# The node's share of a graph layer's third product made ahead of the edge loop, and five weight loads issued inside it

**Profile.** How to read it: one execution, slowest core, us unless ns; L and a number is a source line. 1 busy time by engine, 2 the same in 40 slices (tenths; PEclk the granted TensorE clock), 3 DMA queues, 4 the chain that set the end, 5 groups by cost and what they waited for, 6 DMA issues and landing times.

```text
span 847.0 us, 13204 instructions
## 1 busy us (share of the span) xinstructions
PE 759.0 (90%) x3637; PEld 566.8 (67%) x3638; DVE 631.3 (75%) x1117; ACT 426.7 (50%) x832; POOL 308.2 (36%) x298
## 2 busy tenths in 40 slices
PE   6889996677899974999999999999999999769996
PEld 5666774343347534888888888888888644737774
DVE  7897789998655424999998999989898326443667
ACT  3444012232252213878878888888887325532340
POOL 2412004334050027775556666656630004321120
PEclk9899999998999995999999999999999989669999
DMA  9522205001300677765555555555541000000001
GB/s 249 180 90 91 99 1 199 1 0 52 110 0 1 215 245 150 158 144 119 117 118 117 115 133 112 124 117 124 112 87 64 12 1 19 0 1 0 0 0 50
DMA packets 41674, 74.71 MB, mean 88 GB/s; under 512 B 12724, under 2 KB 17228, under 8 KB 41263
## 3 DMA queue, kind: packets, MB, share of 16 engines
q0 software_dynamic: 18352, 46.24, 24.0%
q1 hardware_dynamic: 23294, 28.13, 10.3%
HBM read 66.75 MB, written 7.60 MB: 88 GB/s over the span
## 4 chain that ended last, share of the span: by engine, by line
PE 72%; DVE 15%; issue 5%; ACT 4%; POOL 1%; DMA 1%; DVEq 0%; ACTq 0%; SPq 0%; POOLq 0%
PE banks L704 10%; PE banks L959 7%; PE banks L946 7%; PE banks L947 7%; PE banks L948 7%; PE banks L733 4%; PE banks L710 4%; PE banks L975 4%; PE banks L712 3%; PE banks L711 3%; PE banks L924 3%; DVE smx L1234 2%; PE banks L941 2%; PE banks L929 2%; DVE WA L1239 2%
## 5 line engine op out<-in xcount | busy, mean ns | idle before, releaser
L404 POOL DMA_INDIRECT WA<-dst_table,idx_now x68 | 115.5, 1698 | 24.6 <-issue 19.8
L947 PE MATMUL banks<-w_lo,h_hi 128*128 128x512 f32 x272 | 107.5, 395 | 0.0
L946 PE MATMUL banks<-w_hi,h_hi 128*128 128x512 f32 x272 | 107.5, 395 | 0.0
L948 PE MATMUL banks<-w_hi,h_lo 128*128 128x512 f32 x272 | 107.2, 394 | 0.0
L395 POOL DMA_INDIRECT WA<-src_table,idx_now x68 | 72.4, 1065 | 36.9 <-POOL idx_now L391 26.4
L959 PE MATMUL banks<-oh,mB 128*128 x600 | 74.5, 269 | 0.9 <-issue 0.9
L959 PEld LDWEIGHTS banks<-oh,mB 128*128 128x128 f32 x600 | 73.1, 192 | 2.2 <-issue 2.0
L1360 DVE SCALAR_TENSOR_TENSOR mB<-uB,banks 128x512 f32<-128x512 f32 x68 | 46.7, 687 | 26.0 <-ACT uB L611 25.5
L609 ACT ACTIVATE uB<-uB 128x512 f32<-128x512 f32 x68 | 43.1, 634 | 43.4 <-DVE uB L1382 43.4
L948 PEld LDWEIGHTS banks<-w_hi,h_lo 128*128 128x128 f32 x272 | 51.1, 188 | 12.3
L733 PE MATMUL banks<-oh_cnt,oh_src 128*128 128x512 f32 x136 | 51.5, 462 | 8.6 <-DVE oh_cnt L1129 8.6
(11 more groups left out here) (257 smaller groups left out, 1879.0 us busy)
## 6 DMA issues: line engine op xcount, KB each, us to landing
WA<-in_L_gnn_W SPq DMA_DIRECT2D x6, 1024.0 KB, 6.7
eaT<-eaT_dram SPq DMA_DIRECT2D x34, 128.0 KB, 2.1
WA<-in_L_gnn_W POOLq DMA_DIRECT2D x4, 1024.0 KB, 9.8
eaT_dram<-eaT_out SPq DMA_DIRECT2D x3, 1280.0 KB, 4.5
WA<-in_L_gnn_Ws SPq DMA_DIRECT2D x3, 1024.0 KB, 15.7
WA<-in_edge_attr SPq DMA_DIRECT2D x2, 768.0 KB, 10.2
WA<-src_table,idx_now POOLq DMA_INDIRECT x68, 3.5
WA<-dst_table,idx_now POOLq DMA_INDIRECT x68, 4.5
```

The source lines that it names most:

```text
L404: eng.indirect_dma_start(out=G[:, 2 * k + j, :], out_offset=None, in_=dst_table, in_offset=bass.IndirectOffsetOnAxis(ap=idx_now[:, k, 2 + ...
L946: eng.matmul(to, hi, w2_hi[:, c, :], start=False, stop=False)
L947: eng.matmul(to, hi, w2_lo[:, c, :], start=False, stop=False)
L948: mm = eng.matmul(to, lo, w2_hi[:, c, :], start=False, stop=(c == NT - 1))
```

**Starting point.**

- median of 3 runs: 845.2 us (843.17 to 846.17)
- profiled execution, its own time: 848.88 us
- its span in the profile: 847.0 us
- TensorE busy (PE): 759.0 us, 90%
- VectorE (DVE), ScalarE (ACT), GpSimd (POOL) busy: 631.3, 426.7, 308.2 us
- chain that ended last, by engine: PE 72%, DVE 15%, issue 5%, ACT 4%, POOL 1%, DMA 1%
- mean granted TensorE clock: 0.946 of full speed

**Task.**

```python
def mish(x):
    return x * jnp.tanh(jax.nn.softplus(x))

edge_feat = jnp.concatenate([x[src], x[dst], edge_attr], axis=-1)   # 8704 x (512 + 512 + 64)
h = mish(edge_feat @ W1 + b1)
messages = mish(h @ W2 + b2)
agg = jax.ops.segment_sum(messages, dst, num_segments=x.shape[0])
u = mish(jnp.concatenate([x, agg], axis=-1) @ W3 + b3)              # "the third product"
out = u @ W4 + b4
y = x + out                                                          # then a layer norm
```

**Change tried.**

- The node's share of the third product moves from the last steps of the loop to the place right behind the two tables. It is closed in its own bank; VectorE adds the bias and keeps the result in four rows of `brow` that are free by then (`SPARE`). Behind the loop only the share of the sums is made on TensorE, and VectorE adds the kept rows to it.
- Of the six weight loads ahead of the tables only W3's first half stays. The other five go out of SyncE one by one, behind the attribute slices of the first five quads of steps. The slices of the first two groups are loaded ahead of the stores of the tables.
- GpSimd's first gathers are put in another order: three plain gathers first, then the adding gathers of groups 0 and 1 directly behind each other.

```diff
--- before.py
+++ after.py
@@ -221,6 +221,7 @@
         SHARE = HEADS // 2
         BV, BO, G1, BE1, B2, G2, BE2 = range(7)
         B1, B4, GAMMA, BETA, L2B2 = range(5)
+        SPARE = (G2, BE2, B1, B4)
         LN_IN0, LN_A, LN_B, LN_IN1, LN_C, LN_IN2, LN_IN3, LN_L3 = range(8)
 
 
@@ -271,37 +272,41 @@
             eng.dma_start(brow[:, GAMMA, :], spread("L1_gnn_gamma")).then_inc(s["rows1_in"], 16)
             eng.dma_start(brow[:, BETA, :], spread("L1_gnn_beta")).then_inc(s["rows1_in"], 16)
             eng.wait_ge(s["ff2_ready"], NT)
-            for c in range(2):
-                eng.dma_start(slot(3 + c), rows(ins["L1_gnn_W3"][c * D:(c + 1) * D, :])).then_inc(s["w3_in"], 16)
+            eng.dma_start(slot(3), rows(ins["L1_gnn_W3"][0:D, :])).then_inc(s["w3_in"], 16)
             eng.wait_ge(s["hb_done"], 2 * NT)
-            eng.dma_start(brow[:, L2B2, :], spread("L2_gnn_b2")).then_inc(s["rows1_in"], 16)
-            eng.wait_ge(s["w2lo_done"], NT)
-            eng.dma_start(slot(2), rows(ins["L1_gnn_W4"])).then_inc(s["w4_in"], 16)
-            eng.wait_ge(s["ff2_ready"], NT)
-            for l in range(LAYERS):
-                eng.dma_start(slot(5 + l), rows(ins["L3_gnn_Ws"][l, 0:D, :])).then_inc(s["wx_in"], 16)
-
-
-            for t in range(NT):
-                eng.wait_ge(s["ptab_taken"], t + 1)
-                eng.dma_start(src_table[t * P:(t + 1) * P, :], y[:, t, :]).then_inc(s["src_stored"], 16)
-            for t in range(NT):
-                eng.wait_ge(s["qtab_taken"], t + 1)
-                eng.dma_start(dst_table[t * P:(t + 1) * P, :], v[:, t, :]).then_inc(s["dst_stored"], 16)
+            eng.dma_start(brow[:, L2B2, :], spread("L2_gnn_b2")).then_inc(s["w4_in"], 16)
+
 
             def load_group(g, k, loaded):
                 eng.dma_start(eaT[:, k, :].bitcast(f32), eaT_dram[:, bass.ds(g * (2 * P), 2 * P)]).then_inc(loaded, 16)
 
-            eng.wait_ge(s["src_stored"], 16 * NT)
-            eng.wait_ge(s["dst_stored"], 16 * NT)
             eng.wait_ge(s["ea_out"], 16 * len(EAT_PARTS))
             load_group(0, 0, s["eaT0"])
             load_group(1, 1, s["eaT1"])
-            with eng.Fori(0, QUADS - 1) as i:
+            for t in range(NT):
+                eng.wait_ge(s["ptab_taken"], t + 1)
+                eng.dma_start(src_table[t * P:(t + 1) * P, :], y[:, t, :]).then_inc(s["src_stored"], 16)
+            for t in range(NT):
+                eng.wait_ge(s["qtab_taken"], t + 1)
+                eng.dma_start(dst_table[t * P:(t + 1) * P, :], v[:, t, :]).then_inc(s["dst_stored"], 16)
+
+            def load_groups(i):
                 eng.wait_ge(s["preA"], 4 * i + 2)
                 load_group(2 * i + 2, 0, s["eaT0"])
                 eng.wait_ge(s["preA"], 4 * i + 4)
                 load_group(2 * i + 3, 1, s["eaT1"])
+
+            load_groups(0)
+            eng.wait_ge(s["w3_in"], 16)
+            eng.dma_start(slot(4), rows(ins["L1_gnn_W3"][D:2 * D, :])).then_inc(s["w3_in"], 16)
+            load_groups(1)
+            eng.wait_ge(s["w2lo_done"], NT)
+            eng.dma_start(slot(2), rows(ins["L1_gnn_W4"])).then_inc(s["w4_in"], 16)
+            for l in range(LAYERS):
+                load_groups(2 + l)
+                eng.dma_start(slot(5 + l), rows(ins["L3_gnn_Ws"][l, 0:D, :])).then_inc(s["wx_in"], 16)
+            with eng.Fori(2 + LAYERS, QUADS - 1) as i:
+                load_groups(i)
 
             eng.wait_ge(s["preA"], T)
             for l in range(LAYERS):
@@ -407,16 +412,19 @@
 
             eng.wait_ge(s["idx_taken"], 4)
             eng.wait_ge(s["src_stored"], 16 * NT)
-            for g in range(6):
-                if g == 2:
-                    eng.wait_ge(s["tab_ready"], 2 * NT)
-                if g >= 4:
-                    eng.wait_ge(s["preA"], 2 * (g - 4) + 2)
+            gather_src(0, 0)
+            gather_src(1, 1)
+            eng.wait_ge(s["tab_ready"], 2 * NT)
+            gather_src(2, 2)
+            eng.wait_ge(s["dst_stored"], 16 * NT)
+            gather_dst(0, 0)
+            gather_dst(1, 0)
+            gather_src(3, 3)
+            gather_dst(2, 0)
+            for g in (4, 5):
+                eng.wait_ge(s["preA"], 2 * (g - 4) + 2)
                 gather_src(g, g % 4)
-                if g == 1:
-                    eng.wait_ge(s["dst_stored"], 16 * NT)
-                if g:
-                    gather_dst((g - 1) % 4, (g - 1) // 4)
+                gather_dst((g - 1) % 4, (g - 1) // 4)
             with eng.Fori(0, (2 * QUADS - 6) // 4) as i:
                 for j in range(4):
                     eng.wait_ge(s["preA"], 8 * i + (2 * j + 6))
@@ -959,8 +967,20 @@
                         eng.matmul(bank[4 + t][:, ws(w)], mB[:, q, t * P:(t + 1) * P], oh[:, q, ws(w)],
                                    start=False, stop=False, skip_group_check=True)
 
+            def node_share(f, k, operand):
+
+                for c in range(NT):
+                    mm = eng.matmul(bank[f], slot(k)[:, c, f * P:(f + 1) * P], operand[:, c, :],
+                                    start=(c == 0), stop=(c == NT - 1))
+                return mm
+
+            eng.wait_ge(s["w3_in"], 16)
+            for f in range(NT):
+                eng.wait_ge(s["qtab_taken"], f + 1)
+                node_share(f, 3, hT).then_inc(s["tab_ready"], 1)
+
             eng.wait_ge(s["ptab_taken"], NT)
-            eng.wait_ge(s["qtab_taken"], NT)
+            eng.wait_ge(s["u_x"], 2)
             eng.wait_ge(s["w1chi_done"], 1)
             eng.wait_ge(s["w1clo_done"], 1)
             eng.wait_ge(s["w2hi_done"], NT)
@@ -969,14 +989,6 @@
             eng.wait_ge(s["win_row"], 16)
             for t in range(NT):
                 clear(bank[4 + t][:, :])
-            def node_share(f, k, operand):
-
-                for c in range(NT):
-                    mm = eng.matmul(bank[f], slot(k)[:, c, f * P:(f + 1) * P], operand[:, c, :],
-                                    start=(k == 3 and c == 0), stop=(k == 4 and c == NT - 1))
-                if k == 4:
-                    mm.then_inc(s["u_ready"], 1)
-
             def step(n, q, quad, g, g_use, first=True, scatters=True, second=True):
 
                 if first:
@@ -987,28 +999,26 @@
                     second_layer(n - 3, (q - 3) % 4, scattering=scatters)
 
             for n in range(8):
+                if n == 3:
+                    eng.wait_ge(s["u_x"], NT)
                 step(n, n % 4, n // 4, n // 2, 0, scatters=n >= 6, second=n >= 3)
             with eng.Fori(1, T // 8) as i:
                 for j in range(8):
                     step(8 * i + j, j % 4, 2 * i + j // 4, j // 2, i)
             for n in range(T // 8 * 8, T + 6):
-                if n in (T + 1, T + 3):
-                    eng.wait_ge(s["w3_in"], 32)
-                    eng.wait_ge(s["mishA"], min(n - 2, T))
-                    node_share(n // 2 - T // 2, 3, hT)
                 step(n, n % 4, n // 4, n % 8 // 2, n // 8, first=n < T, second=n < T + 3)
             for t in range(NT):
                 mm = close(bank[4 + t][:, :])
             mm.then_inc(s["agg_ready"], 1)
 
 
+            eng.wait_ge(s["w3_in"], 32)
+            eng.wait_ge(s["mishA"], T)
             eng.wait_ge(s["mishB"], T)
-            node_share(2, 3, hT)
-            node_share(3, 3, hT)
             eng.wait_ge(s["agg_taken"], NT)
             for f in range(NT):
-                node_share(f, 4, mask)
-            eng.wait_ge(s["w4_in"], 16)
+                node_share(f, 4, mask).then_inc(s["u_ready"], 1)
+            eng.wait_ge(s["w4_in"], 32)
 
             eng.wait_ge(s["hb_done"], 3 * NT)
             for t in range(NT):
@@ -1334,7 +1344,7 @@
 
             eng.wait_ge(s["hb_done"], 2 * NT)
             end_block(LN_B, LN_IN1, 1, G2, sum_ff, y, s["x1_ready"])
-            eng.wait_ge(s["rows1_in"], 16 * 5)
+            eng.wait_ge(s["rows1_in"], 16 * 4)
             for t in range(NT):
                 eng.wait_ge(s["tab_ready"], t + 1)
                 eng.tensor_tensor(y[:, t, :], bank[4 + t][:, :], brow[:, B1, :], ALU.add).then_inc(s["ptab_taken"], 1)
@@ -1343,6 +1353,12 @@
                 eng.tensor_tensor(xres[:, t, :], xres[:, t, :], brow[:, BETA, :], ALU.add).then_inc(s["xb_done"], 1)
             eng.wait_ge(s["hT_ready"], 3 * NT)
             plus_row(B4)
+            eng.wait_ge(s["ptab_taken"], NT)
+            eng.wait_ge(s["hb_done"], 3 * NT)
+            for f in range(NT):
+                eng.wait_ge(s["tab_ready"], 2 * NT + f + 1)
+                eng.tensor_scalar(brow[:, SPARE[f], :], bank[f][:, :], bcol[:, 16 + f:17 + f], None, ALU.add
+                                  ).then_inc(s["u_x"], 1)
 
 
             def step(n, q, first=True, split=True, second=True, finish=True):
@@ -1392,14 +1408,14 @@
 
             def finish_u(f):
                 eng.wait_ge(s["u_rec"], f + 1)
-                eng.wait_ge(s["u_x"], f + 1)
+                eng.wait_ge(s["u_x"], NT + f + 1)
```

(28 more changed lines are left out.)

**Outcome.** Change in run time: -0.76%.

| | before | changed |
|---|---|---|
| median | 846.05 us (843.17 to 848.48, 6 runs) | 840.15 us (839.59 to 840.74, 6 runs) |
| ratio | | 0.9924, 95% interval 0.9905 to 0.9943 |
| span of the profiled execution | 847.0 us | 838.1 us |

A forecast was written before the change was run, and what follows sets the result against it. TensorE was taken to bound the kernel before and after. 9.6 us saved behind the loop less a net 1.2 lost in front gave 8.4, from 845.2 to 836.8 us, range 831.5 to 841.5.

The forecast's parts named there:

- The end: Behind the loop: four matmul groups go, the share of the sums starts at 676.2 instead of 688.07; 9.6 us saved.
- 16.0 less 2.6 of waiting and 2.06 of copies: Behind the loop: 16 us removed, about 2.6 staying idle before the last scatter, 2.06 of ACT copies now standing alone.
- The low clock moved into the share of the sums: Behind the loop: about 2.3 us of slow clock moves into the share of the sums.
- The front: Ahead of the loop: the node's share overruns TensorE's wait for gathered rows, part returns; net loss about 1.2 us.
- The gross price: Ahead of the loop: share and clears end at about 326.6, when step 0 started at 323.56; 3.0 us lost.
- What returns in front: Steps 0 and 1 run at full clock (0.57 before); the second gathered group, awaited for 3.92, comes some 3.7 us earlier.
- The loads in the loop: Edge loop: five weight loads overlap a DMA share of 0.62, gathers run some three groups ahead; nothing charged.
- The strongest way to a slower time: Loop: 1 MB loads delay slices and gathers 3 us in five groups, 15 lost; about 850 us; slower 0.05.

**Why the prediction was right, and where its terms were off.**

The main cause of the outcome is that the node's share of the third product (13.7 us of matmuls) left the end of the edge loop for a wait of TensorE ahead of it. In the traces the front and the loop took the same time before and after (363.93 us), and the end took 7.15 us less, of which 3.28 is a low clock in the one profiled execution of before. Moved alone, with the weight loads and the gathers as they were, the share brought a ratio of 0.9948 (4.4 us); the whole change brought 0.9924 (6.4 us).

Two things limit this. The share did not lie wholly open where it stood: with it left out at the end, the kernel before took 0.9937 of the time, 5.3 us less (interval 3.2 to 7.4), of its 13.7. The rest had filled waits: without it TensorE waits 1.37 and 2.74 us ahead of the last two scatters of messages and 2.25 us ahead of the share of the sums, at a granted clock of 0.50. And it is not the only way to this gain: the earlier loads and gathers alone, with the share left at the end, won 4.6 us. In the trace they shorten the front by 2.76, in the same 10 us wait for the first gathered rows; the rest of the 4.6 may be the end's clock, and is not settled. In the changed kernel the share has used that wait up, so either half alone brings most of what both bring.

The forecast was 8.4 us saved, from 845.2 to 836.8; the time of 840.15 lies in its range. That the sum came out within 2.0 us of the 6.4 is in part luck: it had 2.45 too much saved at the end and 1.2 too much lost in front.

- **The end: 9.6 forecast, 7.15 in the traces.** The share of the summed messages was to start 11.9 us earlier and did so by 9.26, counted from the same second-layer product. (The terms that the forecast names, 16.0 less 2.6 of waiting and 2.06 of copies, give 11.3 and not 11.9.) That the messages `mB` of the last scatter are ready 4.0 us behind the last product was right (4.03). Two things were left out. First, the scatter started 2.19 us behind `mB`: `oh`, VectorE's one-hot targets, ends 0.39 later, and then TensorE reads two loop bounds from SBUF; with no matmuls queued, the time from `oh` to the scatter lies open, 1.80 us. With the reads ahead of the waits it was 0.48; that kernel took 838.35, which the intervals do not separate from 840.15. Second, the last scatter and the close ran at a lowered clock (1.97 and 1.88, where the same two took 1.10 and 1.03 in a kernel with the old end at the full clock). The low clock moved into the share of the sums as said: 2.11 (16.01 less 13.90), with 2.3 forecast. It is no chance of one execution: the changed kernel and five variants without the share at the end show it, each in its trace, and the share of the sums took 15.68 to 16.71 there.
- **The end of before was taken from one execution.** Its two shares behind the close took 9.11 at a granted clock of 0.76; the same code, in a kernel with only the DMA issues changed, took 6.97 at 1.00, and the whole end was 3.28 us shorter. The 9.6 counted that low clock as saved each time; against an end at the full clock the changed kernel's end is 3.87 shorter and not 7.15. The profiled execution of before took 848.88, its runs 843.17 to 848.48. How often the old end runs at the low clock is not settled.
- **The front: a net loss of 1.2 forecast, none in the traces (363.93 both).** The gross price was about right: step 0 starts 2.90 later, 3.0 forecast. With the share left out in front, the changed kernel took 837.23, so its full price there is 3.56 us by the traces, and 2.9 by the medians or 1.2 by the ratios. It is mostly hidden because TensorE would wait 9.24 us for rows anyway.
- **What returns in front was argued wrongly in part.** That steps 0 and 1 run at the full clock is right (granted clock 1.00, against 0.50). That the second group of rows comes earlier is right (its last adding gather is issued 26.73 us behind the start of the tables' last products, against 31.71), and worth nothing beside the share: step 2 then waits 3.11 us for mish of step 0 on VectorE, and with the old order of the gathers it starts at the same point, 37.21 us behind that start, 0.46 later than before. The order and the loads do shorten the front by 2.76 us when the share is not there. So the two halves of the change draw on one wait: alone they gave 0.9948 and 0.9945, which would add up to 9.0 us, and together they gave 6.4. The intervals would still allow a plain sum; it is the traces that show the one wait.
- **The loads in the loop cost nothing, as said.** The slowest attribute slice landed in 5.4 us instead of 4.3, and the adding gathers took a median of 4.9 instead of 4.5 (5.8 instead of 4.4 from 330 to 400 us, where the loads are under way); TensorE waited for no DMA in the loop. The strongest way to a slower time, loads that hold up slices and gathers, did not come about.
- **What the loads add to the moved share is not settled by the times**: 840.15 for the whole change, 841.33 with the loads put back and 840.80 with the order of the gathers put back too have overlapping intervals. The trace with the loads put back differs by 0.6 us in the loop and 0.3 elsewhere.

In the Trainium skill, the page "TensorE: Matmul & The Clock Gate" (HAM oscillation) says that a matmul kernel which waits for data between bursts falls back to half rate. The traces agree: behind the 3.11 us wait for VectorE the granted clock of 329 to 336 was 0.54, and it was 1.00 while the share filled the hole. At the end the waits were shorter, 1.32 and 2.27 us, and the clock of 671 to 677 was 0.50 all the same.

**What to carry to other kernels.**

Work that does not depend on a loop can go into a wait that stands ahead of it. Price it in both places: by what of it lies open where it stands (here 3.2 to 6.5 of 13.7 us in the traces), and by what overruns the wait that is to take it (3.56); and do not add to it the worth of a second change that shortens the same wait. When queued work leaves the end of a loop, look for what it hid: a register read or a wait ahead of the last small instruction comes into the open, and what follows may run at a lower clock. A stretch whose clock was low in the one profiled execution is not a cost that every execution has.

**What was not expected of the hardware.**

- Reading two loop bounds from SBUF into TensorE's registers, with nothing queued, took about 1.3 us: from `oh` to the last scatter it was 1.75 to 1.80 in five traces with the reads behind the waits, and 0.48 in one with the reads ahead. The Trainium skill's page "Advanced Engine Details and Errata" (Control Flow Timing) gives some 51 ns for a branch and 108 ns for a compare and branch; as an estimate from these figures, a branch is a small part of it. No run here times a branch by itself.
- The same matmuls at the end of the loop ran at a granted clock of 0.76 in one kernel's execution and at 1.00 in another's, though TensorE had been busy without a gap up to the last scatters in both (the wait ahead of the last one was 0.89 us in both). The levels are 1.2 and 2.4 GHz; a stretch between them has seen both. Why the clock fell in one of the two stays open.
